# Experts between the last turns of the first attention, and eight steps of the last stage between the last steps of the second attention

### What is the reference?

```python
x = x + attn0(layernorm(x), ctx)     # 16 heads of 8; score biases [8,16,128,128], mask
x = x + experts(layernorm(x))        # 8 experts, hidden 256, squared relu, top 2 weighted
x = x + attn1(layernorm(x), ctx)     # per token: 8 heads over 8 groups of 2 features
x = x + nodes(layernorm(x))          # below

def nodes(inputs):
    nodes = {-1: inputs}
    for c in range(6):               # 8 heads of 16 over 128 tokens
        q = ew[c, 0] * (nodes[c - 1] @ We[eq] + be[eq])
        k = ew[c, 1] * (nodes[snode] @ We[ek] + be[ek])
        v = ew[c, 2] * (nodes[snode + nsrc // 2] @ We[ev] + be[ev])
        nodes[c] = act_w[c] * mha(q, k, v, Wq[c], Wk[c], Wv[c], Wo[c]) + q
    return layernorm(nodes[5])
```

### What does the change do?

It does four things. The normalized inputs of the experts' first four batches are made on VectorE and transposed before turn 9 of the first attention, the first two products of batch 0's first layer lie inside turn 9, and the key and value projections of the second attention are cut in two, ahead of turns 9 and 10. Banks 6 and 7 are freed in the experts' steps: what used them moves to banks 2 and 3, with waits to match. All six weight foldings come in step 0, into banks 6 and 7, and the exponentials of the first gates come at the end of ScalarE's step 0. Steps 0 to 7 of the last stage come behind steps 8 to 12 (two, two, two, one and one); in steps 0 to 8 the scores of item i-3 are computed at the head of a step, into banks 0 and 1 alone, and then the two pairs take turns.

```diff
-        FOLD_BANKS = (2, 3)
+        FOLD_BANKS = (6, 7)
+        AFTER = {8: (0, 2), 9: (2, 4), 10: (4, 6), 11: (6, 7), 12: (7, 8)}
+        EARLY = 8
+        def score_bank(i):
+            return 0 if i <= EARLY - 3 else 2 * ((i - EARLY + 3) % 2)
...
# GpSimd
-            each_batch(attn0, 2)
-            rstd_b(0)
-            for t in range(STEPS):
-                experts_attn1(t)
-            over_items(nodes, 0, NI + 8)
+            each_batch(attn0, 2, {NB: lambda: rstd_b(0)})
+            for t in range(STEPS):
+                experts_attn1(t)
+                if t in AFTER:
+                    over_items(nodes, *AFTER[t])
+            over_items(nodes, EARLY, NI + 8)
...
# TensorE, attn0 behind turn(back, 0) and turn(back, 1)
+                if t.n == NB + 1:
+                    experts_start()
...
+            def experts_start():
+                pe.wait_ge(ld["wb"], 16)
+                pe.wait_ge(s["b_xnT"], 1)
+                experts_in(0, 0)
+                experts_in(0, 1)
...
# TensorE, experts_attn1
                 if cur1 is not None:
                     pe.wait_ge(s["c_xnT"], cur1 + 1)
+                    if cur1 >= 2:
+                        pe.wait_ge(s["c_x"], cur1 - 1)
...
+                    if cur1 is not None:
+                        pe.wait_ge(s["b_x"], cur1 + 1)
                     for g in range(G1 // 2):
...
-                if cur is not None:
+                if cur is not None and t:
                     experts_in(cur, 0)
...
-                    pe.transpose(ps[:, 7, 0:128], ctx1[:, back1 % 2, :], ident[:, :]).then_inc(s["c_ctxT_ps"], 1)
+                    if cur1 is not None:
+                        pe.wait_ge(s["c_q"], cur1 + 1)
+                    pe.transpose(ps[:, 2, 256:384], ctx1[:, back1 % 2, :], ident[:, :]).then_inc(s["c_ctxT_ps"], 1)
...
                     for e in range(4):
-                        last = pe.matmul(ps[:, 6, 0:128], ident[:, :], ytmp[:, prev % 2, e, :],
+                        last = pe.matmul(ps[:, 3, 256:384], ident[:, :], ytmp[:, prev % 2, e, :],
...
                 if t == 0:
-                    fold_weights(range(0, 3))
+                    fold_weights(range(NODES))
                 if t == 1:
-                    fold_weights(range(3, NODES))
                     turn_experts(1)
...
# TensorE, nodes
+                early = step is not None and step <= EARLY
+                if early and (i := at(3)) is not None:
+                    scores(i, 0, i - 1)
                 if back is not None:
                     turn(back, 0)
...
-                if (i := at(2)) is not None:
-                    scores(i)
+                if (i := at(2)) is not None and not (early and step < EARLY):
+                    scores(i, score_bank(i), i - 1 if i < EARLY - 2 else i - 2)
...
-            each_batch(attn0, 3, {NB + 1: keys_values1, NB + 2: lambda: turn_experts(0)})
-            pe.wait_ge(s["kv"], 4)
-            gates(0)
+            each_batch(attn0, 3, {NB + 1: lambda: (keys_values1((0, 1)), turn_experts(0)),
+                                  NB + 2: lambda: keys_values1((2, 3))})
+            gates(0)
             for t in range(STEPS):
                 experts_attn1(t)
-            pe.wait_ge(s["f_wres"], 1)
-            pe.wait_ge(s["c_x"], NB)
-            over_items(nodes, 0, NI + 8)
+                if t in AFTER:
+                    pe.wait_ge(s["b_ym"], 2 * NB)
+                    pe.wait_ge(s["b_relu"], 4 * NB)
+                    over_items(nodes, *AFTER[t])
+            over_items(nodes, EARLY, NI + 8)
...
# ScalarE
+                if t.n == NB + 1:
+                    relu(0, 0)
+                    relu(0, 1)
...
-            each_batch(attn0, 2, {NB + 1: lambda: norm_experts(0)})
-            turned_experts(0)
-            gate_exps(0)
+            each_batch(attn0, 2, {NB + 1: lambda: turned_experts(0)})
...
+                if t == 0:
+                    gate_exps(0)
...
# VectorE
+            def norm_experts(g):
+                dve.wait_ge(s["b_rstd"], g + 1)
+                for b in range(4 * g, 4 * g + 4):
+                    dve.tensor_scalar(xn_b[:, b, :], x_all[:, b, :], mv_a[:, b, 0:1], rstd_a[:, b:b + 1],
+                                      ALU.subtract, ALU.mult).then_inc(s["b_xn"], 1)
...
-            def moe_prelude():
-                stats_experts(0)
-                keys_values1()
-                fold_outputs()
-                means_experts(0)
-            each_batch(attn0, 3, {NB + 1: moe_prelude, NB + 2: moe_biases})
+            each_batch(attn0, 3, {NB: lambda: stats_experts(0),
+                                  NB + 1: lambda: (norm_experts(0), keys_values1((0, 1)), fold_scales()),
+                                  NB + 2: lambda: (keys_values1((2, 3)), fold_outputs(), fold_biases())})
```

More of the change, by code:

```diff
@@ L563, in attn0, with keys_values1 @@
                     scores(front, 3)
-            def keys_values1():
+            def keys_values1(pieces):
                 pe.wait_ge(ld["wc"], 16)
                 pe.wait_ge(s["a_nmax"], 4 * NB + 4)
[L568 to L572, removed]
+                for n in pieces:
+                    if n >= 2:
+                        pe.wait_ge(s["kv"], n - 1)
+                    for b in (2 * n, 2 * n + 1):
+                        last = pe.matmul(ps[:, 2 + n % 2, 256 * (b % 2):256 * (b % 2) + 256], ctxT[:, b, :],
+                                         wc[:, 1:3, :], start=True, stop=True)
+                    last.then_inc(s["kv_ps"], 1)
             def fold_weights(nodes):
@@ L576, in fold_weights @@
                 pe.wait_ge(s["f_wo"], 1)
+                pe.wait_ge(s["a_x"], NB + 2)
                 for c in nodes:
@@ L587, in turn_experts, with experts_in @@
             def turn_experts(g):
-                pe.wait_ge(s["a_r"], NB + 1) if g == 0 else pe.wait_ge(s["a_x"], NB + 2)
                 if g == 0:
-                    pe.wait_ge(s["f_bias"], 1)
+                    pe.wait_ge(s["a_nmax"], 4 * NB + 4)
+                else:
+                    pe.wait_ge(s["f_w"], NODES)
                 for b in range(4 * g, 4 * g + 4):
                     pe.wait_ge(s["b_xn"], b + 1)
-                    pe.transpose(ps[:, 6 + g, 128 * (b % 4):128 * (b % 4) + 128], xn_b[:, b, :],
+                    pe.transpose(ps[:, 6 * g, 128 * (b % 4):128 * (b % 4) + 128], xn_b[:, b, :],
                                  ident[:, :]).then_inc(s["b_xnT_ps"], 1)
             def gates(g):
-                pe.wait_ge(ld["wb"], 16)
+                bank = 6 if g else 2
+                pe.wait_ge(s["kv"], 4)
                 pe.wait_ge(s["b_xnT"], g + 1)
                 for b in range(4 * g, 4 * g + 4):
-                    last = pe.matmul(ps[:, 6 + g, NEXP * (b % 4):NEXP * (b % 4) + NEXP], xnT_b[:, b, :], wg,
+                    last = pe.matmul(ps[:, bank, NEXP * (b % 4):NEXP * (b % 4) + NEXP], xnT_b[:, b, :], wg,
                                      start=True, stop=True)
                 last.then_inc(s["b_gate_ps"], 1)
+            def experts_in(b, k):
+                if 4 * b + k >= 2:
+                    pe.wait_ge(s["b_relu"], 4 * b + k - 1)
+                for m in range(4):
+                    last = pe.matmul(ps[:, k % 2, 128 * m:128 * m + 128], w1[:, 4 * k + m, :], xnT_b[:, b, :],
+                                     start=True, stop=True)
+                last.then_inc(s["b_h_ps"], 1)
+            def experts_start():
[3 more added lines that the diff above has]
+                experts_in(0, 1)
             def experts_attn1(t):
@@ L615, in experts_out @@
                         last.then_inc(s["b_y_ps"], 1)
[L617 to L623, removed]
                 cur, prev, cur1, back1 = (batch(t, k) for k in range(4))
@@ L657, in experts_attn1 @@
                     pe.wait_ge(s["c_ctxT"], back1 + 1)
-                    pe.matmul(ps[:, 7, 128:256], ctx1T[:, back1 % 2, :], wc[:, 3, :], start=True, stop=False)
-                    pe.matmul(ps[:, 7, 128:256], ident[:, :], bo1_row, start=False,
+                    pe.matmul(ps[:, 2, 384:512], ctx1T[:, back1 % 2, :], wc[:, 3, :], start=True, stop=False)
+                    pe.matmul(ps[:, 2, 384:512], ident[:, :], bo1_row, start=False,
                               stop=True).then_inc(s["c_o_ps"], 1)
@@ L663, in experts_attn1 @@
                     pe.wait_ge(s["b_add"], prev + 1)
[L664 to L667, removed]
+                    if back1 is not None:
+                        pe.wait_ge(s["c_ctx"], back1 + 1)
                     for e in range(4):
-                        last = pe.matmul(ps[:, 6, 0:128], ident[:, :], ytmp[:, prev % 2, e, :],
+                        last = pe.matmul(ps[:, 3, 256:384], ident[:, :], ytmp[:, prev % 2, e, :],
                                          start=(e == 0), stop=(e == 3))
@@ L683, in experts_attn1 @@
                     pe.wait_ge(s["l_xn"], ln_before(prev) + 1)
-                    if prev >= 1:
+                    if back1 is not None:
```

(108 more changed lines are left out.)

12 lines of the change are left out of this document (5 added, 7 removed).

### What did one profiled run look like?

The page is one execution under the profiler, slowest core; times in us unless marked ns, Lnnn a source line. Parts: engine busy times, 40 slices in busy tenths (PEclk is TensorE's granted clock), DMA queues, the critical chain, the costliest instruction groups (busy, mean ns, idle before and its releaser), DMA issues. The chain is left out here.

```text
span 458.1 us, 10262 instructions
## 1 busy us (share of the span) xinstructions
PE 385.5 (84%) x3220; PEld 285.2 (62%) x3220; DVE 327.6 (72%) x1018; ACT 296.1 (65%) x1285; POOL 212.6 (46%) x223
## 2 busy tenths in 40 slices
PE   3459697888997788999545899999999999999973
PEld 1225363556986778888434577777777777777651
DVE  4778897984244797777753577777777777777875
ACT  2159686793442535555212399999999999999881
POOL 7948957610013476777761333333333333333323
PEclk9999797997697999999955799999999999999997
DMA  8805555200000000000000000000000000000001
GB/s 290 371 25 168 158 172 155 63 1 1 1 1 0 0 2 1 1 1 1 0 1 0 0 3 2 2 2 2 1 2 2 2 1 2 1 1 2 8 14 30
DMA packets 10901, 17.14 MB, mean 37 GB/s; under 512 B 736, under 2 KB 8032, under 8 KB 10720
## 3 DMA queue, kind: packets, MB, share of 16 engines
q1 hardware_dynamic: 10848, 16.49, 11.1%
HBM read 15.96 MB, written 0.52 MB: 36 GB/s over the span
## 5 line engine op out<-in xcount | busy, mean ns | idle before, releaser
L934 ACT ACTIVATE big_c<-ps,nmax 128x128 f32<-128x128 f32 x384 | 135.5, 398 | 8.4 <-DVE nmax L1330 8.4
L934 ACT ACTIVATION_READ_ACCUMULATOR big_c<-ps,nmax 128x1 f32 x384 | 91.8, 239 | 0.0
L1330 DVE TENSOR_REDUCE nmax<-ps 128x4 f32<-128x512 f32 x96 | 61.8, 686 | 31.5 <-PE ps L748 31.4
L451 POOL TENSOR_TENSOR big_b<-big_a,half 128x512 f32<-128x512 f32 x48 | 49.9, 1040 | 59.1 <-DVE big_a L1315 59.1
L705 PE MATMUL ps<-ident,big_c 128*128 128x128 f32 x384 | 60.3, 280 | 0.5 <-ACT big_c L934 0.4
L820 ACT ACTIVATE big_c<-big_a,nmax 128x128 f32<-128x128 f32 x128 | 49.6, 390 | 14.8 <-DVE nmax L1005 14.6
L748 PE MATMUL ps<-big_b,big_a 64*128 64x512 f32 x192 | 55.0, 650 | 0.0
L705 PEld LDWEIGHTS ps<-ident,big_c 128*128 128x128 f32 x384 | 42.6, 141 | 10.8 <-ACT big_c L934 10.4
L515 PE MATMUL ps<-big_b,nodesT 128*128 128x512 f32 x64 | 36.7, 691 | 14.1 <-DVE big_b L1042 14.1
L444 POOL COPY rrow<-rden 128x128 f32<-128x128 f32 x48 | 14.0, 291 | 68.9 <-DVE rden L1300 68.9
L775 PEld LDWEIGHTS ps<-big_d,v 128*32 128x32 f32 x768 | 18.1, 109 | 36.8 <-issue 36.8
(11 more groups left out here) (175 smaller groups left out, 865.1 us busy)
## 6 DMA issues: line engine op xcount, KB each, us to landing
big_a<-in_fside SPq DMA_DIRECT2D x16, 512.0 KB, 4.7
wd<-in_wd SPq DMA_DIRECT2D x6, 512.0 KB, 6.0
wb<-in_wb SPq DMA_DIRECT2D x1, 2052.0 KB, 15.4
x_all<-in_x SPq DMA_DIRECT2D x1, 512.0 KB, 3.9
ctxT<-in_ctxT SPq DMA_DIRECT2D x1, 512.0 KB, 4.7
rows<-in_rows SPq DMA_DIRECT2D x1, 512.0 KB, 5.9
out<-wb SPq DMA_DIRECT2D x8, 64.0 KB, 1.6
wa<-in_wa SPq DMA_DIRECT2D x1, 320.0 KB, 5.1
```

Source lines behind the costliest of these rows:

```text
L451: pool.tensor_tensor(km3[:, i % 3, :, :], qk[:, b, 1, :].unsqueeze(1).to_broadcast([E, H3 // 2, T]), half3[:, :].unsqueeze(2).to_broadcast ...
L934: act.activation(p3[:, i % 2, 4 * k + h, :], ps[:, 2 * (i % 2) + k, 128 * h:128 * h + 128], ACT.Exp, bias=nmax3[:, i % 2, 4 * k + h:4 * k ...
L1330: dve.tensor_reduce(nmax3[:, i % 2, 4 * k:4 * k + 4], ps[:, 2 * (i % 2) + k, :].rearrange("p (h k) -> p h k", k=T), AX_X, ALU.max, negate= ...
```

### What were the times without the change?

| | |
|---|---|
| median of 3 runs | 457.9 us (457.49 to 460.29) |
| profiled execution: its time, its span | 459.85 us, 458.1 us |
| mean granted TensorE clock | 0.92 |
| TensorE busy | 385.5 us (84%) |
| VectorE busy | 327.6 us (72%) |
| ScalarE busy | 296.1 us (65%) |
| GpSimd busy | 212.6 us (46%) |

### What was predicted before the run?

The prediction saw no engine near full in the drain, bound by a chain through one batch at a time, and TensorE busy 12.39 of 15 us at the front; 457.9 - 3 (front) - 1 (drain) = 453.9, about 454 us, range 445 to 463.

### What happened to the run time?

The kernel now needs 0.62% more time.

| | before | after |
|---|---|---|
| median of 20 runs each | 458.66 us | 461.12 us |
| range | 454.04 to 460.32 us | 457.92 to 463.25 us |
| after over before | | 1.0062, 95% interval 1.0033 to 1.0090 |
| profiled execution: time, span | 459.85 us, 458.1 us | 457.94 us, 456.1 us |

The change made the kernel slower by 0.3 to 0.9%. The two profiled executions stand the other way round than the medians: that of after is among its fastest runs, that of before among its slowest. The traces therefore show how long the stretches are; which kernel is faster is for the medians to say.

The account below looks back on a forecast made before the run.

Parts of the forecast that it names:

- the two steps behind step 8: In the drain, their projections, evictions and key maskings come ahead of the drain's own products: estimated 5 us more.
- a moved step with one pair of banks: In the last stage, scores, maxima and exponentials run one after another: about 5.4 us a step in place of 3.88.
- partly behind turns 10 to 12: In the drain, five such serial steps lie partly behind these turns; with the delayed turns they eat nearly all of 27 us.
- a gain of 1 us for the drain: What was left of about 27 us after the serial steps and delayed turns in the drain: 1 us.
- the 27 us saved: Last stage, first projection to the ninth: three short filling steps and five full ones, about 27 us if moved steps cost nothing.
- 3 us for the front: At 100 to 115 us, two expert products fill TensorE's gaps; later gate weights and folding give some back: 3 us saved.
- The slower case that it named: Low clock and serial scores hold up turns 10 to 12: drain 8 us longer, about 463 us; slower by over 1%: 0.22.

Follow-up runs that it names:

- front alone: The change with its last stage put back behind step 12 with two pairs of score banks, as in the kernel before: 449.62 us, ratio 0.9818 against the kernel before.

### Why was the prediction wrong?

The time went up by 0.6% (458.66 to 461.12 us); 454 us had been forecast, faster by 1%. The measured time lies inside the range of 445 to 463 us, and the direction is wrong. The front here is the stretch up to the end of step 8 of the experts and the second attention; the drain is what follows, up to the first product of item 8 of the last stage. The main cause of the outcome: in the traces the new front is worth about 12 us, and the drain becomes 12.0 us longer. The one pair of score banks, with the scores at the head of the step, costs 10.8 us where the eight steps all lie behind the attention, and laying them between the attention's steps wins none of it back.

With the drain put back to the old form the kernel took 449.6 us, ratio 0.982 (0.973 to 0.990); with the front put back it took 469.6 us, ratio 1.022 (1.013 to 1.032); with the change's eight steps all laid behind the attention, one pair kept, 459.9 us, ratio 1.0075 (1.0037 to 1.0112), like the change itself (1.0062). By these ratios the front is worth 8.3 us (4.4 to 12.2) and the drain costs 10.2 us (5.9 to 14.5); together that is 1.9 us slower, where the change measured 2.8 us (1.5 to 4.1).

The drain, in the traces, from the last transpose of step 8 on, in us:

| kernel | step 9 | step 10 | from there to the first product of item 8 | sum |
|---|---|---|---|---|
| before | 12.54 | 6.89 | 28.37 | 47.80 |
| front alone | 12.53 | 6.89 | 28.81 | 48.23 |
| two steps behind step 8, two pairs of banks | 17.72 | 6.89 | 24.15 | 48.76 |
| eight steps behind step 12, two pairs, scores at the head | 12.54 | 6.90 | 32.09 | 51.53 |
| eight steps behind step 12, one pair | 12.54 | 6.90 | 39.63 | 59.07 |
| the change | 16.76 | 13.88 | 29.12 | 59.76 |

No run lays all eight steps between the attention's steps with two pairs of banks, so what one pair costs in that order is inferred from the kernels with the steps behind step 12.

Step by step:

- The prediction held that the two steps behind step 8 would lengthen step 9 by 5 us. Right: 4.2 us in the change, 5.2 us where they were moved alone. What was moved is in the way of the attention's own work by as much as it saves behind it.
- It put a moved step with one pair of banks at 5.4 us in place of 3.88. Right in size where the steps stand alone at a granted clock of 1.00: 5.61 us. In the change three of four rounds took 7.0 to 7.3 us, at mean clocks of 0.69, 1.00 and 0.76, with the attention's last work between; in the round at 1.00 TensorE waited 1.88 us for the attention's norm.
- It then took these steps as lying "partly behind turns 10 to 12" and left a gain of 1 us for the drain. This is the step that failed. Its own terms, five steps at 5.4 us and 5 us of delay in step 9, come to 32 us against the 27 us saved, so the gain rested on 6 us or more of such overlap. On balance there was none: the drain became 12.0 us longer. Against the kernel with the steps behind step 12, steps 9 and 10 grew by 11.2 us and the rest shrank by 10.5 us. Step 10 alone grew by 7.0 us (6.89 to 13.88 us), which the sum had at nothing. The price of one pair was too low as well: five steps at 1.5 us more are 7.6 us, and 10.8 us were measured with the eight steps behind the attention. With two pairs at the same place of the program 3.3 us of it were left.
- It took 3 us for the front, because gate weights and foldings would end later and give some back. Measured with the drain put back: 12.1 us from the first key product to the end of step 8 (128.42 to 116.28 us), and 8.3 us (4.4 to 12.2) in the whole time. So this term was too small. The foldings gave nothing back; moving them all ahead of step 1 won 3.75 us, since in step 1 they had stood ahead of the norm on VectorE and in TensorE's own program. The rest of the new order won 8.4 us; what the place of the gate weights does was not run alone.
- The slower case that it named, serial scores at a low clock that hold up steps 10 to 12, is what the drain did, at 12 us in place of 8. Its total of 463 us was nearly met by luck: the front gained more than it was given.

How step 10 grew is seen on GpSimd in the timeline of after (start, length, instruction, idle ahead and who ended it):

```profile
234.57 1.04 POOL L451 TENSOR_TENSOR big_b<-big_a,half 128x512 f32<-128x512 f32 x1 [3.22 <-DVE big_a L1344]
238.14 1.04 POOL L451 TENSOR_TENSOR big_b<-big_a,half 128x512 f32<-128x512 f32 x1 [2.53 <-DVE big_a L1344]
239.13 1.26 POOL L397 TENSOR_TENSOR big_c<-big_c 128x512 f32<-128x512 f32 x1
```

L397 is the attention's sum for batch 7, and TensorE's next product of step 10 waited for it. Before, this sum stood right behind the norm's root (L430 there, L434 now) of step 9. Now two key masks of the last stage (L451) stand ahead of it, with waits of 3.22 and 2.53 us until VectorE had evicted their projections. TensorE's product began 0.94 us behind the transpose that ends step 9 before (241.94 to 242.88 us) and 8.24 us behind it now (232.21 to 240.45 us), which is about the whole growth of step 10. GpSimd was busy for only 3.86 of 14 us there: idle time is no free room if the program can't pass by a wait.

The Trainium skill says in "Perfetto Trace Analysis", section "Optimization Strategy", that a kernel with several regimes "may be improved by interleaving those regimes". In the drain no run shows a gain from it: the two interleaved steps with two pairs of banks left it at 48.76 us against 48.23. The front, where two expert products lie inside the first attention, became shorter, but no run parts their share of the 8.4 us from that of the divided keys and values and the moved norm. The same page of the Trainium skill says under "Matmuls" that independent groups should rotate through different PSUM banks, so that the evacuation of one overlaps the next group's products. The traces agree: with one pair a round took 5.61 us, with two pairs 4.79 us at the same place, and 3.88 us with the scores computed a step ahead.

What stays open: in the trace of the change the front wins 11.7 us (116.75 against 128.42 us) and the drain loses 12.0 us, so they cancel, and the medians say 1.5 to 4.1 us slower. The traced execution of the change is one of its two fastest, and it has the highest mean granted clock of its 20 runs: the three runs at 0.936 to 0.940 took 457.9 to 459.1 us, the five at 0.914 to 0.918 took 462.4 to 463.3 us. The time up to the first key product differs between traces by up to 4.2 us (below). So the trace stands for the change's fast runs, and in which stretch its usual runs are slower was not isolated. Nor was it tried to part the 8.4 us of the front between the higher clock and the filled gaps.

### What carries over to other kernels?

Work laid into another stage's idle time pays only by what its waits don't add to that stage's chain, on every engine's program: compare the lengthening of the host steps with what is saved behind them before counting busy shares. Look at what the guest gives up to fit in; here it was the second pair of score banks, and its price of 7.5 us, with 3.3 us for the place of the scores, made 10.8 of the 12.0 us that were lost. A change of several parts wants each part run alone: the front of this one was worth 1.8% by its runs (1.0 to 2.7%), hidden under the drain.

### What did the runs show of the hardware?

- TensorE's granted clock followed the order of the work. From 100 to 115 and from 115 to 125 us it was 0.77 and 0.66 with the old front, and 0.77 and 0.67 again with the old front put back; in the six traces with the new front it was 0.95 to 1.00 and 0.90 to 1.00. The idle time of these windows does not tell them apart: TensorE was idle for 2.6 of the first 15 us before and for 1.0 in the change, but for 2.3 in the front alone, at 1.00. What set the clock there stays open.

```profile
100.00:115.00 15.00, 12.73 (x138) 10.56 (x136) 8.92 (x31) 7.86 (x26) 0.00 (x0) 1.00 0.01 3
```

The row is that of the front alone. The same 32 first-layer products of batch 0 took 5.61 us before and 3.98 us in the front alone (two groups of 1.95 and 2.03 us).
- Putting products into the drain did not lift the clock of step 9: 0.50 before, with TensorE busy for 5.06 of 12.54 us, and 0.50 in the change, busy for 8.00 of 16.76 us. In step 10 it was 0.50 before (busy for 4.21 of 6.89 us) and 0.62 in the change (8.81 of 13.88 us).
- The first 98 us had mean granted clocks from 0.86 to 0.97 among the six traces with the new front, whose programs are the same up to there. The three with 0.95 and 0.97 came to the first key product at 98.64 to 98.87 us, the three with 0.86 to 0.90 at 100.58 to 102.82 us. The two traces with the old front had 0.91 and came to it at 100.79 and 100.98 us.
